# Norms by pairs inside the second attention step, ties settled by marks, and the masking pass in the other arm

### What is the reference?

```python
h = relu(layernorm(x))
R = rownorm(adj + eye);  Z = 0;  Xf = Xa = h
for n in range(2):
    A = top_p_attention(Xa, W1, W2, W3)      # softmax((Xa W1' W2')(Xa W3')'), top 0.9 of each row, renormed
    Xf, Xa = R @ Xf, A @ Xa
    Z = Z + Xf @ U1[n].T + Xa @ U2[n].T
x = x + layernorm(h + Z) * ln_g + ln_b
h = relu(layernorm(x))
Wh = h @ W
e = leaky_relu((Wh @ a[:128])[:, None] + (Wh @ a[128:])[None, :], 0.2)
out = x + softmax(where((adj > 0) | eye, e, -9e15)) @ Wh
```

### What does the change do?

In step 2 the layer norms, `Wh` and the scores of a pair are computed three pairs behind its masking (`norm_1`, `norm_2`, `rectify` on VectorE, `scale` on POOL, `flip`, `wh`, `dst` on TensorE and ScalarE); their section after step 2 goes, and its whole-array loads and stores become loads and stores by pairs. The loop of step 2 has one more round on its end. `settle` first looks whether the open rows are only ties: up to eight kept entries equal to the cut are marked by a matching pass, and one pass masks the tile by the marks; a tile that has another cause goes through `search`, the old way. `keep` stands in the other arm of the branch. Two constants of the border estimate change. One weight tile of the edge attention moves to the buffer of `k_t`.

```diff
-FEW = 20.0
-BUMP = 2.0
+FEW = 24.0
+BUMP = 1.6
...
+            if 2 <= g < NP + 2 and s == 5:
                 yield ("norm", G - 2, 0)
-            if g >= 2 and s == 7:
+            if 2 <= g < NP + 2 and s == 7:
                 yield ("out", G - 2, 0)
             if g >= 2 and n == 0 and s == 9:
                 yield ("q", G - 2, 0)
+            if g >= 3 and n == 1 and s == 9:
+                yield ("flip", G - 3, 0)
+            if g >= 3 and n == 1 and s == 11:
+                yield ("wh", G - 3, 0)
+            if g >= NP + 1 and n == 1 and s == 11:
+                yield ("dst", G - 3, 0)
...
+            def scale(f, ready, done):
+                pool.wait_ge(ready, f + 1)
+                pl.tensor_tensor(ln_r[:], ln_v[:], half_minus[:], ALU.pow)
+                pl.drain()
+                pl.tensor_tensor(ln_t[:], ln_r[:], ln_r[:], ALU.mult)
+                pl.drain()
+                pl.tensor_tensor(ln_t[:], ln_t[:], ln_v[:], ALU.mult)
+                pl.drain()
+                pl.tensor_scalar(ln_t[:], ln_t[:], -0.5, 1.5, ALU.mult, ALU.add)
+                pl.drain()
+                pl.tensor_tensor(ln_r[:], ln_r[:], ln_t[:], ALU.mult).then_inc(done, 1)
+
             for n in range(STEPS):
...
                 moments(NP * n)
                 moments(NP * n + 1)
-                for g in range(-1, NP - 1):
+                for g in range(-1, NP + 2 + n):
                     G = NP * n + g
+                    if n and g >= 3:
+                        scale(g - 3, spread_2, scale_2)
+                    if g + 1 >= NP:
+                        if n and g < NP + 2:
+                            scale(g - 2, spread_1, scale_1)
+                        continue
                     there = [tile_no(n, g + 1, j) for j in range(2)]
                     target(there[0])
                     density(n, there[0])
@@ -564,6 +624,8 @@
                         second_parts(there[0])
                     density(n, there[1])
                     shortfall(n, there[1])
+                    if n and g >= 2:
+                        scale(g - 2, spread_1, scale_1)
                     if n:
...
+            def flip_out(G):
+                use = ring["flip", G, 0]
+                act.wait_ge(tp_full, use + 1)
+                sc.copy(xn_t[:, 0:256], ps_tp[:, use % 2, 0:256]).then_inc(tp_out, 1)
+
+            def wh_out(G):
+                use, f = ring["wh", G, 0], G % NP
+                bank = ps_tp[:, use % 2, 0:2 * D + 4].rearrange("p (j c) -> p j c", j=2)
+                act.wait_ge(tp_full, use + 1)
+                sc.copy(h2_new if f < NP - 1 else xa_nat[:, 2 * f:2 * f + 2, 0:D], bank[:, :, 0:D])
+                sc.copy(ends[:, 2 * f:2 * f + 2, :], bank[:, :, D:D + 2]).then_inc(tp_out, 1)
+
+            def dst_out(G):
+                use, f = ring["dst", G, 0], G % NP
+                act.wait_ge(tp_full, use + 1)
+                sc.copy(d_1[:, 256 * f:256 * f + 256], ps_tp[:, use % 2, 0:256]).then_inc(tp_out, 1)
...
+            def any_row_of_each():
+                v.drain()
+                for j in range(2):
+                    v.transpose(each_t[:, j, :], each[:, j, :])
+                v.drain()
+                v.tensor_reduce(each_r, each_t, AX.X, ALU.max)
+                v.drain()
+                for q in range(4):
+                    v.tensor_copy(each_4[:, :, q], each_r[32 * q:32 * q + 1, :])
+                v.drain()
+                v.tensor_reduce(flag_i[:], each_4, AX.X, ALU.max)
+                v.drain()
+                return [v.value_load(flag_i[0:1, j:j + 1], min_val=0, max_val=1) for j in range(2)]
...
             def settle(G, tiles):
...
+                for j in range(2):
+                    v.scalar_tensor_tensor(sel[:, j, :], cum[:, j, 0:TOP], need[:, j:j + 1], srt[:, j, 1:1 + TOP],
+                                           ALU.is_lt, ALU.mult)
+                v.tensor_scalar(try_t[:], vst[:], 8.5, None, ALU.mult)
+                v.memset(each, 0.0)
+                v.drain()
+                for j in range(2):
+                    v.scalar_tensor_tensor(drop[:, j, 0:TOP], sel[:, j, :], vst[:, j:j + 1], sel[:, j, :], ALU.is_le,
+                                           ALU.mult, accum_out=below[:, j:j + 1])
+                v.tensor_tensor(try_m[:], srt[:, :, 1 + TOP], vst[:], ALU.is_ge)
+                v.drain()
+                v.tensor_tensor(open_row[:, :, 2], below[:], try_t[:], ALU.is_gt)
+                v.drain()
+                v.tensor_tensor(open_row[:, :, 2], open_row[:, :, 2], try_m[:], ALU.max)
+                for j in range(2):
+                    v.max(last_kept[:, j, :], drop[:, j, 0:TOP])
+                v.drain()
+                v.tensor_reduce(each[:, :, 0], open_row[:], AX.X, ALU.max)
+                to_search = any_row_of_each()
+                for j in range(2):
+                    with v.If(to_search[j] != 0):
+                        search(G, tiles[j], j)
+                for j in range(2):
+                    v.match_replace(w_buf[:, 0:N], last_kept[:, j, :], tiles[j], 2.0)
                     v.drain()
+                    v.scalar_tensor_tensor(tiles[j], w_buf[:, 0:N], vst[:, j:j + 1], tiles[j], ALU.is_gt, ALU.mult
+                                           ).then_inc(e_kept, 1)
...
+            def search(G, tile, j):
+                one, k = slice(j, j + 1), 2 * (G % 2) + j
+                border_t, inv, goal = hi[:, k:k + 1], irho[:, k:k + 1], tgt[:, k:k + 1]
...
+                v.scalar_tensor_tensor(w_buf[:, 0:N], tile, cur[:, 0, one], tile, ALU.is_gt, ALU.mult,
+                                       accum_out=cur[:, 1, one])
+                v.drain()
...
+                take_off(tile, j, goal)
+                v.memset(vst[:, one], 0.0)
+                v.drain()
...
+            def spread(src, done):
+                v.tensor_reduce(ln_m[:], src, AX.X, ALU.add)
+                v.drain()
+                v.tensor_scalar(ln_m[:], ln_m[:], 1.0 / D, None, ALU.mult)
+                v.drain()
+                v.tensor_tensor(zh_in, src, ln_m[:].unsqueeze(2).to_broadcast([P, 2, D]), ALU.subtract)
+                v.drain()
+                for j in range(2):
+                    v.scalar_tensor_tensor(w_buf[:, N - 2 * D + D * j:N - D + D * j], zh_in[:, j, :], 1.0, zh_in[:, j, :], ALU.mult, ALU.mult,
+                                           accum_out=ln_v[:, j:j + 1])
+                v.drain()
+                v.tensor_scalar(ln_v[:], ln_v[:], 1.0 / D, LN_EPS, ALU.mult, ALU.add).then_inc(done, 1)
+
+            def norm_1(f):
+                dve.wait_ge(tp_out, ring["out", NP + f, 0] + 1)
+                dve.wait_ge(zx_load, 32 * (f + 1))
+                if f == 0:
+                    dve.wait_ge(s_gb, 32)
+                v.tensor_tensor(zh_in, zh_in, z_out[:], ALU.add)
+                v.tensor_tensor(x_in, x_in, b_sb.unsqueeze(1).to_broadcast([P, 2, D]), ALU.add)
+                v.drain()
+                spread(zh_in, spread_1)
+
+            def norm_2(f):
+                dve.wait_ge(scale_1, f + 1)
+                for j in range(2):
+                    v.scalar_tensor_tensor(zh_in[:, j, :], zh_in[:, j, :], ln_r[:, j:j + 1], g_sb, ALU.mult, ALU.mult)
+                v.drain()
+                v.tensor_tensor(x_in, x_in, zh_in, ALU.add).then_inc(x2_ready, 1)
+                v.drain()
+                spread(x_in, spread_2)
+
+            def rectify(f):
+                dve.wait_ge(scale_2, f + 1)
+                if f:
+                    dve.wait_ge(wh_store, 16 * f)
+                v.scalar_tensor_tensor(h2_new, zh_in, 0.0, ln_r[:].unsqueeze(2).to_broadcast([P, 2, D]), ALU.max, ALU.mult
+                                       ).then_inc(ln_done, 1)
...
                         recips(2 * (G - 2))
                     if g < NP:
                         if new:
                             take_in(there[0], 1)
                         nearest(here[0])
+                        if n and g >= 3:
+                            norm_2(g - 3)
                         if new:
                             take_in(there[1], 0)
                         under(here[1])
                         if new:
                             take_in(there[1], 1)
-                    if g >= 2:
+                    if g >= NP and n:
+                        norm_2(g - 3)
+                        rectify(g - 3)
+                    if n and g == NP + 1:
+                        dve.wait_ge(d_load, 16)
+                        v.tensor_scalar(d_02[:, 0:FAR], d_1[:, 0:FAR], 0.2, None, ALU.mult)
+                    if 2 <= g < NP + 2:
                         recips(2 * (G - 2) + 1)
                     if g >= NP:
+                        if n and g < NP + 2:
+                            norm_1(g - 2)
                         continue
                     nearest(here[1])
+                    if n and g >= 3:
+                        rectify(g - 3)
                     border_value(G)
```

(129 more changed lines are left out.)

235 lines of the change are left out of this document (113 added, 122 removed).

### What does the profiler show before the change?

One profiled execution on the slowest core, in us unless ns is written; L12 is line 12 of the kernel. 1 busy time (PEld: TensorE's weight loads), 2 busy tenths in 40 slices (PEclk: granted clock), 3 DMA queues, 4 the chain that ended last, 5 costly groups with the idle time before them and its releaser, 6 DMA issues.

```text
span 2705.8 us, 43495 instructions
## 1 busy us (share of the span) xinstructions
PE 2050.1 (76%) x15432; PEld 1789.2 (66%) x15432; DVE 2088.5 (77%) x3633; ACT 1864.6 (69%) x2902; POOL 718.9 (27%) x1363
## 2 busy tenths in 40 slices
PE   3569999998769994487864884885888905699988
PEld 1258877887658882276743774774777903689888
DVE  3598888888898812987798878878877254999996
ACT  3687887888657735998855896887798302566665
POOL 0143333334223201332343324333332000111110
PEclk9789999999989996699877997998899957899999
DMA  3012222232212340022211221221222352545542
GB/s 89 35 36 90 94 93 87 86 96 82 85 53 85 101 135 21 3 83 67 67 49 51 70 80 51 67 80 55 67 65 81 98 159 64 190 174 194 190 174 75
DMA packets 68043, 238.32 MB, mean 88 GB/s; under 512 B 6864, under 2 KB 44240, under 8 KB 47312
## 3 DMA queue, kind: packets, MB, share of 16 engines
q1 hardware_dynamic: 66640, 234.22, 26.1%
q10 hardware_dynamic: 1152, 1.05, 0.2%
HBM read 220.69 MB, written 14.55 MB: 87 GB/s over the span
## 4 chain that ended last, share of the span: by engine, by line
PE 32%; ACT 21%; DVE 21%; issue 11%; DVEq 9%; ACTq 4%; DMA 1%; SPq 1%; POOL 0%; POOLq 0%
PE ps_lg L1319 5%; PE ps_tp L1358 5%; DVE e_ring L1238 5%; ACT unread L680 4%; PE ps_r L1383 4%; PE ps_r L1368 4%; DVEq L1248 4%; PE ps_a L1368 4%; ACT e_ring L647 4%; PE ps_a L1383 4%; ACT at_ring L752 2%; DVEq L1044 2%; ACTq L732 2%; DVE w_buf L1113 2%; DVE xf_nat L1229 2%
## 5 line engine op out<-in xcount | busy, mean ns | idle before, releaser
L752 ACT COPY at_ring<-ps_tp 128x512 f32<-128x512 f32 x512 | 288.3, 579 | 344.7 <-PE ps_tp L1358 340.7
L1319 PE MATMUL ps_lg<-k_t,q_cur 64*128 64x512 f32 x1024 | 289.8, 689 | 270.3 <-DVE e_ring L989 254.8
L680 ACT ACTIVATE unread<-e_ring,minus,rate 128x4096 uint8<-128x4096 f32 x108 | 410.8, 3804 | 4.8 <-issue 0.3
L1358 PE MATMUL ps_tp<-ident,e_ring 128*128 128x128 f32 x1728 | 281.4, 288 | 108.5 <-ACT at_ring L752 108.5
L1319 PEld LDWEIGHTS ps_lg<-k_t,q_cur 64*128 64x128 f32 x1024 | 98.1, 206 | 374.1 <-DVE e_ring L989 256.5
L1057 DVE MAX8 cand<-w_buf 128x8 f32<-128x256 f32 x1024 | 340.1, 415 | 0.1
L1050 DVE SCALAR_TENSOR_TENSOR w_buf<-e_ring,hi 128x4096 f32<-128x4096 f32 x54 | 242.2, 4485 | 121.9 <-ACT hi L743 114.6
L989 DVE TENSOR_SCALAR_CACHE_REDUCE e_ring<-ps_lg 128x2048 f32<-128x2048 f32 x108 | 247.5, 2292 | 110.0 <-PE ps_lg L1319 103.9
L1358 PEld LDWEIGHTS ps_tp<-ident,e_ring 128*128 128x128 f32 x1728 | 206.2, 147 | 180.9 <-ACT at_ring L752 142.4
L1151 DVE SCALAR_TENSOR_TENSOR e_ring<-e_ring,vst 128x4096 f32<-128x4096 f32 x54 | 240.3, 4483 | 69.5 <-issue 69.5
L499 POOL TENSOR_SCALAR tgt<-zrow 128x1 f32<-128x1 f32 x64 | 107.4, 1678 | 698.2 <-ACT e_ring L647 572.3
(11 more groups left out here) (322 smaller groups left out, 4814.8 us busy)
## 6 DMA issues: line engine op xcount, KB each, us to landing
adj_ring<-in_adjt SPq DMA_DIRECT2D x128, 1024.0 KB, 5.1
adj_ring<-in_adj SPq DMA_DIRECT2D x16, 2048.0 KB, 7.7
e_ring<-in_adj SPq DMA_DIRECT2D x16, 2048.0 KB, 7.9
q_cur<-q_scratch SPq DMA_DIRECT2D x64, 64.0 KB, 2.7
z_scratch<-z_out SPq DMA_DIRECT2D x32, 128.0 KB, 3.6
e_ring<-z_scratch SPq DMA_DIRECT2D x2, 2048.0 KB, 16.6
x_scratch<-h_nat SPq DMA_DIRECT2D x1, 2048.0 KB, 8.6
x_scratch<-e_ring SPq DMA_DIRECT2D x1, 2048.0 KB, 13.9
```

The source lines that it names most:

```text
L680: sc.activation(unread[:], exps_of(T), (ACT.Relu, ACT.Sign)[kind], bias=minus1[:], scale=rate[:, k:k + 1], accum_out=sums[:, k, kind:kind ...
L752: sc.copy(at_ring[:, i % 4, :], ps_tp[:, use % 2, :]).then_inc(tp_out, 1)
L1319: mm = t_.matmul(ps_lg[:, u, 512 * c:512 * c + 512], q_cur[rows, g % 2, P * j:P * j + P], k_t[rows, col:col + 512], start=True, stop=True)
L1358: mm = t_.transpose(bank[:, P * i:P * i + P], exps_of(T)[:, P * blk:P * blk + P], ident[:])
```

### What were the times without the change?

| | before |
|---|---|
| median of 3 runs (lowest to highest) | 2699.59 us (2698.91 to 2704.72) |
| profiled execution, its own time | 2707.6 us |
| its span | 2705.8 us |
| busy: TensorE, VectorE, ScalarE, POOL | 2050.1, 2088.5, 1864.6, 718.9 us |
| mean granted TensorE clock | 0.894 |

### What was predicted before the run?

The prediction saw norms running in one file, searches in unsettled pairs, and in step 2 ScalarE nearly without idle time and VectorE with some slack. Sum: 2699.6 - 105 - 70 + 24 = about 2548 us, between 2495 and 2610.

### Faster or slower?

New time over old: 0.9537, so faster.

| | before | after |
|---|---|---|
| median (lowest to highest) | 2699.25 us (2698.23 to 2704.72, 4 runs) | 2574.81 us (2572.85 to 2577.59, 4 runs) |
| span of the profiled execution | 2705.8 us | 2575.8 us |

The ratio is 0.9537, with a 95% interval of 0.9522 to 0.9552: faster by 124.4 us. The time lay within the range that was forecast, 27 us above the forecast.

The account below looks back on a forecast made before the run.

Parts of the forecast that it names:

- The section of norms: Between step 2's last attention tile and edge attention: norms done pair by pair save about 105 of 135 us, leaving 30 us.
- The settling: Five unsettled pairs, about 45 us each: marks need about 20 us extra, mostly covered by slack; 70 us taken back.
- The loop of step 2: About 6 us more VectorE work and 1.2 us more ScalarE work a pair; charged 1.5 us for each of 14, 21 us.
- The start: At the start of the kernel: a charge of 3 us.

### Why the total held and some of its steps did not

**The main cause.** Most of the 124.4 us come from unsettled pairs (pairs with a row whose exact cut stays open, which take an extra branch) that VectorE gets through faster or that no longer occur, not from the norms. With the new settling, the masking pass in the other arm of its branch and the constants alone the kernel before fell by 96.1 us (to 2604.2 us); with the norms by pairs alone it fell by 32.4 us (to 2667.9 us). Within the settling, putting the two old constants back into the changed kernel cost 37.5 us, and a second masking pass in unsettled pairs cost 32.8 us. The whole settling is worth 93.1 us beside the norms (2667.9 - 2574.8), so some 23 us are left for the marks in place of the search. That rest is worked out and was not run by itself; by the lengths of the four unsettled pairs of step 2 it is 30 us (377.9 us together with the norms and the old settling, 347.7 us with marks and the second masking pass).

**The section of norms: the step was right, what it left out was not.** The prediction let 105 of 135 us go and kept a chain of 30 us for the last pair. From the last projection to the first edge scores the time fell by 114.2 us (136.7 to 22.5). But the prediction took the stretch ahead of the last projection as unchanged, and that grew by 37.4 us (60.4 to 97.8), so the end gained 76.8 us and not 105. Two new waits did it, and they overlap. Behind each pair's store of 1 KB of scores, written in pieces of 4 bytes, the next transfer in the queue landed 9.7 us later (an adjacency block of 1 MB after 14.9 us instead of 5.2), and TensorE ran dry, for 4.8 us just ahead of this stretch and 5.8 us in it; with those stores left out the kernel took 2546.0 us, 28.9 us less, and this stretch was 25.6 us shorter. And VectorE, whose program has the wait ahead of the last reciprocals, waited 24.4 us for the broadcast scores, 14.2 us where those stores were left out. With that wait moved behind the last norms the kernel took 2564.4 us, 10.5 us less: the stretch was 22.8 us shorter, and the next one lost 13.0 us to the first edge block, which then landed after 22.5 us. This is the step that failed: the loads and stores by pairs were taken as free.

**The settling: the right mechanism, sized too low.** The prediction charged an old unsettled pair about 45 us of VectorE and a new one 20 us, covered by slack, and took 70 us back. Old unsettled pairs in step 2 took 88.2 us against 59.5 us of a settled one, so they cost 28.7 us, with the rest hidden. With the new settling and the norms three took 69.9 to 73.4 us, 7 to 11 us over a settled pair, and one, where a search was still needed, 99.6 us, dearer than the 94.6 us by the old settling with the norms beside it. By the four lengths the new settling brings 65 us (377.9 to 312.8 us together), and 66 us without the norms: for four pairs nearly the 70 us that the prediction took for five. What made it more was not in the prediction: the constants leave pair 12 of step 1 settled (53.0 instead of 87.6 us), and marks do not settle it, since with the old constants it went through the search again and took 93.8 us. The diff showed the two constants, and the prediction passed over them.

**The loop of step 2: the right kind of charge, sized too low, above all for unsettled pairs.** The prediction charged 1.5 us for each of 14 pairs, 21 us. Over the whole of step 2, from first to last border value, the norms cost 48.3 us beside the new settling (926.8 to 975.1 us). The four unsettled pairs have 26.3 us of it, 4.6 to 9.5 us each, as VectorE sets their pace (two more masking passes of 4.4 us made each of them 8.6 to 8.8 us longer) and has some 5.3 us more to do in a pair; the eleven others have 22.0 us, 2 us each. Six settled pairs of step 2 take 61.7 to 62.9 us in the mean in the six kernels with the norms, and 59.5 and 59.7 us in the two without. Two settled pairs, in the kernel before and in the changed one, as stretches (us, then busy us of TensorE, its weight loads, VectorE, ScalarE and POOL, granted clock, DMA share, GB/s):

```profile
1930.70:2050.40 119.70, 102.29 (x730) 89.35 (x731) 90.78 (x190) 106.87 (x180) 38.52 (x112) 0.91 0.23 74
```

```profile
1875.50:2003.80 128.30, 105.76 (x755) 93.08 (x756) 101.41 (x234) 111.35 (x190) 51.82 (x132) 0.90 0.32 75
```

VectorE has 10.6 us more to do in two pairs and ScalarE 4.5 us more; the stretch grew by 8.6 us. VectorE's waits for the border value fell from 17.7 to 3.9 us in the two pairs, so part of its new work was hidden there, as the prediction said, but its waits for TensorE's logits grew from 3.0 to 10.3 us. The prediction read ScalarE as nearly without idle time; it had 12.8 us before and 16.9 us after, which speaks against its added work as the cause of the longer pair. What made the logits later was not isolated.

**The start.** The charge of 3 us matches 139.5 to 142.3 us to the first border value, but the kernel with the settling alone, which has none of the new products there, shows 141.4 us, and all kernels of this case lie between 139.5 and 144.7 us; what made it was not isolated, and the match proves nothing.

**The sum.** The norms were forecast to bring 105 - 24 = 81 us and brought 32.4; the settling was forecast to bring 70 and brought 96.1. The two misses, 49 us too much and 26 us too little, have opposite signs, and so the total, 27 us off, lay within the range: in part that was luck.

### What carries over to other kernels?

When a section that stood in one file is spread over a loop, count its small transfers as work of the loop: look at what is issued behind each of them in the same queue, and at which engine's program meets the wait first. A branch that only some tiles take is priced by the length of the tile that takes it against its neighbours, not by its busy time; and a pair that is already paced by one engine pays a further pass nearly in full (8.7 us of two passes of 4.4 us here). Look through a diff for constants that decide how often a branch is taken: here two numbers were worth as much (37.5 us) as a masking pass saved in each tile of four pairs (32.8 us).

### What did the runs show of the hardware?

A store of 1 KB in pieces of 4 bytes held the transfer behind it for 9.7 us, whether that was 1 MB (14.9 against 5.2 us) or 128 KB (11.6 against 1.9 us): in this queue the price did not grow with the size. Six of the fourteen 128 KB stores issued just ahead of such a store also landed late, after 9.7 to 12.2 us, where without the stores of scores they took 3.1 to 3.8 us. By the packet counts such a store is 256 packets: the stretch from 1200 to 2000 us has 21144 with eleven of these stores and 18327 without them. The time does not go into moving these packets: behind the last such store the engines moved nothing from 2122.2 to 2132.1 us, and only then the transfer behind it counted as landed. The Trainium skill, page "DMA: Bandwidth & Descriptors", section "Specifications", asks for at least 512 B for transfers at line rate; the trace agrees in the direction, and the 9.7 us are its own number.

Between the register test and the first masking pass of a settled pair VectorE sat idle with no wait that the trace shows ("issue"): 64.7 us over 27 pairs before and 89.9 us over 28 after, that is 2.4 and 3.2 us a pair, from 1.2 to 6.6 us. The other arm of the branch did not take this away.
